# Attention products issued for two key blocks at a time beside a feed-forward stream

### What does this kernel compute?

```python
xn = _layernorm(x, axis=-1)                       # x: (16, 2048, 1024)
# attention: 16 heads of 64; keys and values from a convolution of stride 2, so 1024 keys
q = x @ q_w.T + q_b
k = xd @ k_w.T + k_b
v = xd @ v_w.T + v_b
att = jnp.einsum('bhnd,bhmd->bhnm', q, k) * scale
att = jax.nn.softmax(att, axis=-1)
out = jnp.einsum('bhnm,bhmd->bhnd', att, v)
s = out.transpose(0, 2, 1, 3).reshape(B, N, C) @ out_w.T + out_b
# feed-forward: all 8 experts (D=1024, H=2048) for every token, one gate factor per token
h = jax.nn.gelu(jnp.einsum('nd,edh->neh', xf, w1) + b1, approximate=False)
y = jnp.einsum('neh,ehd->ned', h, w2) + b2
g = _silu((y * norm_g[:, None, None]).sum(axis=1).reshape(B, S, D))
x = x + s * g
```

### What was edited?

Where every second-layer group was followed by one key block, now every second group (i = 0, 2, 4, ...) is followed by the values and ones of the two key blocks scored earlier, and then the scores of the next two; the groups between have no attention work. Inside a pair the four values matmuls come first, then the four ones matmuls. The last pair of a chunk with two jobs is finished behind the last group. On ScalarE the Ln and Exp of a job come right after its eighth exponential, where in chunks with two jobs they came, for the first job, one exponential later. The number and shapes of all matmuls, exponentials and transfers stay.

```diff
@@ -481,38 +481,43 @@
                                       start=(cc == 0), stop=(cc == 7))
                     mm.then_inc(s_qp, 1)
 
-                def score(k):
-                    n, kc = k // 8, k % 8
+                def scores(bt):
+                    n, kc = bt // 4, 2 * (bt % 4)
                     pr = (n % 16) // 2
                     if kc == 0:
                         e.wait_ge(s_q, n + 1)
                         e.wait_ge(s_k, 16 * (b + 1))
                         e.wait_ge(s_h, 16 * gc + 16)
-                    if k >= 2:
-                        e.wait_ge(s_ex, k - 1)
-                    e.matmul(SL[k % 2][:, 0:512], kf[0:64, pr, kc * 128:(kc + 1) * 128],
-                             q[0:64, n % 2, :], start=True, stop=True)
-                    e.matmul(SL[k % 2][:, 512:1024], kf[64:128, pr, kc * 128:(kc + 1) * 128],
-                             q[64:128, n % 2, :], start=True, stop=True).then_inc(s_sc, 1)
-
-                def values(k):
-                    n, kc = k // 8, k % 8
+                    for d in range(2):
+                        if bt > 0:
+                            e.wait_ge(s_ex, 2 * bt - 1 + d)
+                        ks = slice((kc + d) * 128, (kc + d + 1) * 128)
+                        e.matmul(SL[d][:, 0:512], kf[0:64, pr, ks],
+                                 q[0:64, n % 2, :], start=True, stop=True)
+                        e.matmul(SL[d][:, 512:1024], kf[64:128, pr, ks],
+                                 q[64:128, n % 2, :], start=True, stop=True).then_inc(s_sc, 1)
+
+                def values(bt):
+                    n, kc = bt // 4, 2 * (bt % 4)
                     pr = (n % 16) // 2
-                    e.wait_ge(s_ex, k + 1)
                     if kc == 0:
                         e.wait_ge(s_ao, n)
                         e.wait_ge(s_q, JB[gc] + nj)
                         e.wait_ge(s_v, 16 * (b + 1))
-                    st, sp_ = kc == 0, kc == 7
-                    e.matmul(pV0[0:64, :], vp[:, kc, pr * 128:pr * 128 + 64], X[:, k % 2, 0:512],
-                             start=st, stop=sp_)
-                    e.matmul(pV0[64:128, :], vp[:, kc, pr * 128 + 64:pr * 128 + 128],
-                             X[:, k % 2, 512:1024], start=st, stop=sp_)
-                    e.matmul(pV1[0:64, :], ones[:, 0:64], X[:, k % 2, 0:512], start=st, stop=sp_)
-                    e.matmul(pV1[64:128, :], ones[:, 0:64], X[:, k % 2, 512:1024],
-                             start=st, stop=sp_).then_inc(s_av, 1)
-
-                k0, k1 = 8 * JB[gc], 8 * JB[gc + 1]
+                    for d in range(2):
+                        e.wait_ge(s_ex, 2 * bt + d + 1)
+                        st, sp_ = kc + d == 0, kc + d == 7
+                        e.matmul(pV0[0:64, :], vp[:, kc + d, pr * 128:pr * 128 + 64],
+                                 X[:, d, 0:512], start=st, stop=sp_)
+                        e.matmul(pV0[64:128, :], vp[:, kc + d, pr * 128 + 64:pr * 128 + 128],
+                                 X[:, d, 512:1024], start=st, stop=sp_)
+                    for d in range(2):
+                        st, sp_ = kc + d == 0, kc + d == 7
+                        e.matmul(pV1[0:64, :], ones[:, 0:64], X[:, d, 0:512], start=st, stop=sp_)
+                        e.matmul(pV1[64:128, :], ones[:, 0:64], X[:, d, 512:1024],
+                                 start=st, stop=sp_).then_inc(s_av, 1)
+
+                b0, b1_ = 4 * JB[gc], 4 * JB[gc + 1]
                 for i in range(16):
                     dh, t = i // 8, i % 8
                     if i % 8 == 0:
@@ -530,12 +535,12 @@
                     if nj:
                         if c == 13 and i == 0:
                             e.wait_ge(s_gv, 10 * p + 1)
-                        if i == 0:
-                            score(k0)
-                        if k0 + i + 1 < k1:
-                            score(k0 + i + 1)
-                        if i >= 1 and k0 + i - 1 < k1:
-                            values(k0 + i - 1)
+                        if i % 2 == 0:
+                            bt = b0 + i // 2
+                            if b0 < bt <= b1_:
+                                values(bt - 1)
+                            if bt < b1_:
+                                scores(bt)
                     if gc in LNB and i % 4 == 2:
                         if i == 2:
                             if gc == 1:
@@ -555,7 +560,7 @@
                             e.wait_ge(s_ex, 8 * JB[gc])
                         o_group(p, 0, i - 8)
                 if nj == 2:
-                    values(k1 - 1)
+                    values(b1_ - 1)
             for t in range(8):
                 o_group(NPASS - 1, 1, t)
 
@@ -629,9 +634,8 @@
                         e.wait_ge(s_kv, 32 * (b + 1))
                     e.activation(out=X[:, k % 2, :], in_=SL[k % 2], func=AF.Exp,
                                  scale=SCALE_ATT).then_inc(s_ex, 1)
-                    m = k - 1 if (k < k1 - 1 or nj == 1) else k
-                    if (k % 8 == 0 and k > k0) or k == k1 - 1:
-                        n = (k - 1) // 8 if k < k1 - 1 else k // 8
+                    if k % 8 == 7:
+                        n = k // 8
                         e.wait_ge(s_av, 8 * (n + 1))
                         if n > 0:
                             e.wait_ge(s_rb, 2 * n)
```

### What does the profiler show before the change?

The page is one execution under the profiler, slowest core; times in us unless marked ns, Lnnn a source line. Parts: engine busy times, 40 slices in busy tenths (PEclk is TensorE's granted clock), DMA queues, the critical chain, the costliest instruction groups (busy, mean ns, idle before and its releaser), DMA issues.

```text
span 4631.9 us, 59233 instructions; the slowest of 8 cores (4618.2 to 4631.9 us)
## 1 busy us (share of the span) xinstructions
PE 4433.6 (96%) x21522; PEld 1851.0 (40%) x21522; DVE 1041.7 (22%) x1624; ACT 1611.1 (35%) x2053; POOL 447.4 (10%) x851
## 2 busy tenths in 40 slices
PE   6999999999999999999989999999998999999998
PEld 2444333444443343444434433344443443444443
DVE  3241111111422112111333311111113112111214
ACT  2324443333333433333322244433332333333332
POOL 1101010011010010110011100010010110111000
PEclk9999999999999999999999999999999999999999
DMA  7535343445544443444484444343345433444343
GB/s 146 94 67 80 48 69 58 64 67 77 127 87 73 67 69 60 65 73 64 85 150 85 76 63 65 56 68 63 59 78 127 67 66 61 64 72 69 60 69 91
DMA packets 146467, 352.67 MB, mean 76 GB/s; under 512 B 17416, under 2 KB 17544, under 8 KB 144656
## 3 DMA queue, kind: packets, MB, share of 16 engines
q0 software_dynamic: 121856, 297.92, 41.3%
q1 hardware_dynamic: 24336, 50.97, 3.4%
HBM read 629.90 MB, written 16.78 MB: 140 GB/s over the span
## 4 chain that ended last, share of the span: by engine, by line
PE 85%; ACT 4%; DMA 4%; issue 3%; DVE 2%; SPq 1%; ACTq 0%; DVEq 0%; POOLq 0%
PE pA L438 35%; PE pB L527 34%; PE pV L507 4%; PE pV L511 2%; DMA out<-xt 2%; PE pA L479 2%; PE pS L493 2%; ACT L611 2%; PE pA L493 1%; ACT X L630 1%; ACT h L611 1%; DMA ows<-ow 1%; PE pS L408 1%; DMA obc<-ob 1%; PE pS L378 1%
## 5 line engine op out<-in xcount | busy, mean ns | idle before, releaser
L527 PE MATMUL pB<-W,h 128*128 128x512 bf16 x8192 | 1893.9, 381 | 11.4 <-DVE y L817 11.4
L438 PE MATMUL pA<-xn,W 128*128 128x512 bf16 x8192 | 1806.4, 379 | 49.0 <-ACT h L611 49.0
L821 DVE TENSOR_TENSOR y<-pB,y 128x512 f32<-128x512 f32 x960 | 662.7, 690 | 3075.9 <-PE pB L527 3075.9
L527 PEld LDWEIGHTS pB<-W,h 128*128 128x128 bf16 x8192 | 757.6, 98 | 1075.2 <-issue 247.8
L438 PEld LDWEIGHTS pA<-xn,W 128*128 128x128 bf16 x8192 | 778.9, 98 | 1005.4 <-issue 86.5
L611 ACT ACTIVATE h<-pA,b1s 128x512 bf16<-128x512 f32 x1024 | 697.3, 687 | 1174.4 <-PE pA L438 1173.7
L262 POOL DMA_DIRECT2D W<-w x512 | 270.3, 529 | 1625.7 <-PE pA L438 1612.6
L630 ACT ACTIVATE X<-pA 128x1024 bf16<-128x1024 f32 x256 | 261.5, 1022 | 323.5 <-PE pV L512 323.5
L268 POOL DMA_DIRECT2D W<-w x256 | 135.3, 535 | 2328.8 <-PE pB L527 2307.1
L630 ACT ACTIVATE X<-pS 128x1024 bf16<-128x1024 f32 x256 | 262.2, 1024 | 274.9 <-PE pV L512 274.3
L611 ACT ACT_TABLE_LOAD x60 | 77.0, 1283 | 454.0 <-PE pA L438 435.0
(11 more groups left out here) (113 smaller groups left out, 1520.3 us busy)
## 6 DMA issues: line engine op xcount, KB each, us to landing
W<-w POOLq DMA_DIRECT2D x512, 256.0 KB, 4.2
W<-w POOLq DMA_DIRECT2D x256, 512.0 KB, 7.5
xt<-x SPq DMA_DIRECT2D x64, 256.0 KB, 3.5
out<-xt SPq DMA_DIRECT2D x64, 256.0 KB, 3.7
xt<-x SPq DMA_DIRECT2D x24, 512.0 KB, 4.7
qws<-qw POOLq DMA_DIRECT2D x32, 256.0 KB, 5.6
ows<-ow POOLq DMA_DIRECT2D x7, 1024.0 KB, 12.5
y<-x SPq DMA_DIRECT2D x8, 512.0 KB, 13.4
```

The lines of the kernel that those rows point to most:

```text
L438: mm = e.matmul(A[i % 2], W1[:, u, cc, :], xn[half][:, cc, ts * 512:(ts + 1) * 512], start=(cc == 0), stop=(cc == 7))
L527: mm = e.matmul(B[i % 2], h[:, u, t * 128:(t + 1) * 128], W2[:, dh, u, :], start=(u == 0), stop=(u == 7))
L821: e.tensor_tensor(out=y[:, dh, t, :], in0=B[i % 2], in1=y[:, dh, t, :], op=ALU.add).then_inc(s_y, 1)
```

### How fast was the old version?

| | |
|---|---|
| Time, median of 3 runs | 4642.79 us (4635.55 to 4651.48) |
| The profiled execution's own time | 4633.42 us |
| Span of its slowest core | 4631.9 us (cores 4618.2 to 4631.9) |
| TensorE busy | 4433.6 us, 96% of the span |
| ScalarE, VectorE, GpSimd busy | 1611.1 us (35%), 1041.7 us (22%), 447.4 us (10%) |
| Mean granted clock of TensorE | 0.993 to 0.994 on every core |
| Exponential of one key block (L630) | 512 of them, 1.02 us each |
| Load of ScalarE's function tables | 60 listed at L611, 1.28 us each |

### Did it help?

The kernel now needs 2.6% less time.

The kernel after takes 4524.49 us (median), beside 4647.14 us for the kernel before in the same comparison: a ratio of 0.9736, 95% interval 0.9699 to 0.9772. That is about 122 us, 2.6%, faster.

The account below looks back on a forecast made before the run. The prediction took TensorE's own stream to bound the second layer where jobs run. Savings of 69 + 28 + 8 = 105 us, with perhaps a few us given back, led to a forecast of 4540 us, range 4518 to 4572.

Parts of the forecast that it names:

- What bounds the stage: Second layer where jobs run: TensorE's own stream is the limit, hardly ever without work; ScalarE and VectorE have slack.
- Fewer changes of shape: TensorE's second layer with attention matmuls: 690 changes of matmul shape fewer, at 0.10 us each, save 69 us.
- The wait for the first exponential: Between scores and values of a chunk: this wait (28.3 us, 50 times) should go, with two groups now between them.
- The wait for the previous job's output: On TensorE's path in the second layer: this wait (8.2 us, 14 times) should go too.
- The way it could have ended slower: Exponentials of a pair not done in time: 0.5 us at each of 256 pairs, 128 us, giving about 4666 us.
- The few us that the forecast held possible: Last pair of a two-job chunk: only one group hides its exponentials, perhaps a few us given back.
- the forecast of 105 us: Total saving on TensorE's path: 69 us for shape changes, 28 and 8 us for the two waits.

### Why was the prediction right?

The main cause: the attention matmuls (64 array rows for the scores, 64 columns for values and ones) interrupt a stream of 128x128 matmuls, and each change of shape costs TensorE about 0.1 us. Handling two key blocks at a time removes 690 of 1508 such changes on each core, 69 us, and puts two second-layer groups between scores and values, which removes two waits, 48 us. Together with 7 us of small steps that is the 124 us by which the starts in the two traces show the chunks with attention work shortened (124.3 us by their durations), and the time fell by 122 us, from 4647.14 to 4524.49 us (ratio 0.9736, 0.9699 to 0.9772).

- **What bounds the stage.** The forecast held TensorE's own stream for the limit, with slack on ScalarE and VectorE. That was right: neither a matmul nor an exponential became faster, TensorE was busy 96% of the span before and 95% after, and the time fell by what TensorE's stream lost.
- **Fewer changes of shape: 69 us forecast, 69 us measured.** The excess over a plain step of 0.216 us, summed over all steps between two shapes, falls from 146.0 to 76.7 us by the median step of each kind (0.31 to 0.32 us) and its count. It is not the change of operands: from the last second-layer matmul to the next chunk's first layer, with other weights and another output but the same shape, the step is 0.216 us in all 36 chunks with one job. Nor is it a semaphore wait in TensorE's stream: TensorE waits for VectorE's semaphore before each second-layer group, and where one such group follows another the step is 0.216 us in all 216 places before and all 458 after. That it is the change of shape, and not the leaving of the feed-forward stream, was tested: with values, ones and scores of the two blocks alternating again inside each pair, which adds 412 changes and leaves the feed-forward stream where it was, the second layers of the one-job chunks grew from 34.24 to 34.93 us and those of the two-job chunks from 40.79 to 42.34 us, 46.2 us in all, and the time was 4574.78 us, 0.9825 of before.
- **What happens at a change of shape** is known in part. The Trainium skill, "TensorEngine Tiling (Array Packing)", section "Key Properties", says that changing the tiling mode drains TensorE. The steps of this trace fit that, with 0.31 to 0.32 us from start to start across a change of shape and 0.216 us without one, but they don't show a drain. What the trace shows beside the price is that weight loads lose their head start: in the kernel before, the load for the first matmul behind a change starts less than 0.01 us before that matmul (median), the load for a matmul of the same shape as the one before it about 0.21 us. The load itself takes 0.09 to 0.11 us, about the price of a change; that this is the cause was not tested.
- **The wait for the first exponential: 28 us forecast, about 39 us measured.** This term was too small. It was taken from the list of waits (28.3 us, 50 times, 0.56 us each). By the starts each case cost about 0.75 us: the scores came 0.63 us late, and the step from them to the values took 0.44 instead of 0.32 us. In the kernel before with only this wait removed, by one group more between the first scores and their values in its 36 one-job chunks and at the same number of shape changes, the sum of these second layers fell by 27.8 us, 0.77 us each; for 50 chunks that is 39 us. The same run shows how little of the gain the distance between scores and values brings: 27.8 of the 72.0 us that the one-job chunks gained.
- **The wait for the previous job's output: 8 us forecast, about 9 us measured.** It stood 14 times before; at one of these places the values came 0.93 us after the scores instead of 0.32, 0.61 us late. The 9 us are the excess at these steps, read from the starts, once the 14 waits for an exponential in the same chunks are taken off at the size found in the one-job chunks. The wait is not in the list after; no run took it away alone.
- **Small steps: none forecast, 7 us measured.** The step behind a change into the 64-column shape takes 0.237 us, the steps after it 0.212 us. With about half as many entries into that shape this saved about 5 us; between second-layer matmuls another 2.5 us went, and a few tenths were lost elsewhere.
- **The way it could have ended slower** was that a pair's two exponentials aren't ready in time. They were: the trace after has no entry of the values waiting for ScalarE, since two groups take 3.5 us and the table load and two exponentials 1.28 + 2 x 1.02 us. The few us that the forecast held possible for the last pair of a two-job chunk, with one group to cover its exponentials, came to under 1 us: at these 14 places the first values follow the group at the usual 0.31 us, the second come 0.26 instead of 0.24 us behind them, and the step into the next chunk is 0.03 us longer than elsewhere.
- **What the forecast didn't name.** At the start of the third pass TensorE waits once for VectorE, which waits for reloaded x, while the transfers fill the DMA engines (a busy share of 0.98 to 1.10 in this wait, kernel after, core 2). That wait was 2.9 to 10.8 us by core in the first trace of before and 7.5 to 27.7 us in the first of after, so from the one trace to the other the slowest core's span fell by only 107 us. In a second trace of the unaltered kernel before it was 6.1 to 25.5 us, in a second one of after 8.0 to 26.3 us: it varies from one execution to the next, and as far as two traces of each kernel tell (means over cores 7.8 and 15.9 us before, 17.8 and 16.4 us after) it isn't the change's doing. Mean over cores, the first two spans differ by 115 us, and by 125 us with this wait taken out of both, close to the 124.3 us of the chunks. Why it falls on some cores and not on others was not tried.

So the mechanism, the sign and the count of shape changes were right, and the forecast of 105 us fell about 18 us short: 11 us because the wait for the exponential was priced by its idle entry, 7 us for small steps that it left out.

### What carries over to other kernels?

Where small-shape matmuls are laid into a stream of full ones, count the changes of shape, read the price of one from the starts around it (here 0.10 us over a plain step of 0.216 us), and group work of one shape; the busy share doesn't show this cost (here 96% before and 95% after). Price a wait by how late the matmuls behind it start, against the same steps elsewhere in the trace where nothing is waited for; the idle entry alone named 0.56 of 0.75 us here. When grouping makes a producer's work come in bursts, check that the distance to the consumer covers the whole burst (here 3.3 us of ScalarE's work under 3.5 us of matmuls at the start of a chunk).

### What did the runs show of the hardware that was not expected?

Behind a stop of about 25 us TensorE's granted clock was at half for a while. The stretches around the wait at the start of the third pass, kernel after, core 2 (length, busy us of PE, PEld, DVE, ACT and POOL with counts, granted clock, DMA share, GB/s):

```profile
2302.00:2309.00 7.00, 6.78 (x32) 2.83 (x30) 2.77 (x4) 0.69 (x1) 3.70 (x7) 1.00 0.69 138
2309.00:2316.00 7.00, 0.00 (x0) 0.00 (x0) 0.83 (x2) 0.00 (x0) 0.00 (x0) 0.68 1.10 214
2316.00:2323.00 7.00, 0.00 (x0) 0.00 (x0) 1.25 (x2) 0.00 (x0) 0.00 (x0) 0.50 1.05 149
2323.00:2330.00 7.00, 0.00 (x0) 0.00 (x0) 0.00 (x0) 0.00 (x0) 0.00 (x0) 0.50 0.98 157
2330.00:2337.00 7.00, 3.40 (x9) 1.20 (x10) 3.92 (x7) 0.00 (x0) 0.00 (x0) 0.50 0.57 179
2337.00:2344.00 7.00, 6.56 (x26) 2.69 (x26) 4.55 (x8) 0.00 (x0) 0.00 (x0) 0.87 0.39 143
```

The granted clock fell from 1.00 (2.4 GHz) to 0.50 (1.2 GHz) while TensorE had nothing to do, and stayed there in the stretch in which work resumed. So the stop costs more than its length: on core 0 of the same execution, behind its wait of 27.7 us, eleven of the first steps between matmuls take 0.43 us, where 0.216 us is the step at 1.00: about 2.6 us lost over the first 13 steps. DMA was at 0.98 to 1.10 of its 16 engines during the stop.
